# Experts 1 to 3 of an AdaLN block on eight cores: the first layers on h as seven block products in Strassen's way instead of eight

### Which function is being tuned?

```python
h = _layernorm(x) * (1 + ca) + sa
x = x + ga * attention(h)          # one head, band of 256 keys, no softmax, layer norm behind it
h = _layernorm(x) * (1 + cb) + sb
# feed-forward part: all four experts for every token, two of them weighted per token
e0 = jax.nn.silu(h @ sw_w1) * (h @ sw_w3) @ sw_w2                     # 1024 -> 4096 -> 1024
eq = h @ me_eq_w + me_eq_b
sym = (eq @ me_wv + me_bv) @ me_wo + me_bo
e1 = jax.nn.gelu(sym @ me_c1w + me_c1b) @ me_c2w + me_c2b             # 1024 -> 2048 -> 1024
syn = h @ ce_syn_w + ce_syn_b
attn = (syn @ ce_wv + ce_bv) @ ce_wo + ce_bo
h2 = _layer_norm(syn + attn, ce_n1g, ce_n1b)
ff = jax.nn.relu(h2 @ ce_f1w + ce_f1b) @ ce_f2w + ce_f2b
h2 = _layer_norm(h2 + ff, ce_n2g, ce_n2b)
e2 = h2 @ ce_gen_w + ce_gen_b
e3 = jax.nn.gelu(h @ ml_w1 + ml_b1) @ ml_w2 + ml_b2                   # 1024 -> 4096 -> 1024
x = x + gb * (rw[..., None] * gathered).sum(axis=2)                   # router's two of e0..e3
```

### What was edited?

The product of h (two halves of K by two halves of 512 tokens) with a 1024 x 256 slot of m2, m1 or ml1 (two halves of K by two of 128 outputs) is formed as a 2x2 block product with seven block products instead of eight, in Winograd's form. Each block product is 4 matmuls of 128x512. Four sums of h's blocks (S1 to S4) are formed once a quarter by DVE and lie in the parts of kring and vring that attention doesn't use. Four sums of the weights' blocks (T1 to T4) are formed by DVE in the ring in the first quarter; SyncE stores each slot with its sums (7 blocks) to DRAM, and the later quarters load that. A group of seven products uses four PSUM banks; ACT copies three partial results out of PSUM (into hA and stmp, idle by then), DVE adds them back to what PSUM holds, and ACT applies the function. The last product of a group is issued behind the second product of the next. The ring is now of 32 units of 512 columns: 8 a slot of the split kind in the first quarter, 7 later, 4 for all other slots. The applying of expert 2's norms moves from behind m1 and ml1 to behind c2 and ml2's first half, and gen moves behind ml2's first half.

```diff
@@ -30,8 +30,10 @@
 DC_CAPL, DC_CBPL, DC_GA, DC_GB, DC_GW, DC_GB2 = 0, 8, 16, 24, 32, 40
-NSLOT = 8
 SLOT = 2048
+UNIT = 512
+RING = 32
+NLOAD = 12
 STEPS = 48
...
@@ -174,6 +180,20 @@
         acc16 = accs[:, :].bitcast(BF16)
+        kflat = kring[:, :, :, :].rearrange("p s k t -> p (s k t)")
+        vflat = vring[:, :, :].rearrange("p s t -> p (s t)")
+        hflat = hA[:, :, :].rearrange("p k t -> p (k t)").bitcast(F32)
+        sflat = stmp[:, :, :].rearrange("p k t -> p (k t)").bitcast(F32)
+        def held(i):
+            return hflat[:, i * 512:(i + 1) * 512] if i < 4 else sflat[:, (i - 4) * 512:(i - 3) * 512]
+        def hsum(q, i):
+            pair = (q, q + 2)[i % 2] % 3
+            flat = (kflat, vflat)[i // 2]
+            return flat[:, pair * 2048:(pair + 1) * 2048].rearrange("p (kc t) -> p kc t", t=512)
         rrow, rrbf = wq[0:1, 0:8], stmp[0:1, 0, 0:8]
         bvrow, bvrbf = gtmp[0:1, :, :], grow[0:1, 0, :]
...
+        def put_in_ring(key):
+            q, nm, _ = key
+            n = 4 if nm not in SPLIT else 7 if q else 8
+            if cursor[1] + n > RING:
+                cursor[1] = 0
+            u = cursor[1]
+            place[key] = cursor[0], u
+            displaced[key] = sorted({k for k in holder[u:u + n] if k is not None},
+                                    key=lambda k: place[k][0])
+            holder[u:u + n] = [key] * n
+            cursor[0] += 1
+            cursor[1] += n
+            loads.append(key)
         def wview(key, n):
-            o = (ringpos.get(key, 0) % NSLOT) * SLOT
+            o = place.get(key, (0, 0))[1] * UNIT
             return wring[:, o:o + SLOT].rearrange("p (kc n) -> p kc n", n=n)
+        def wunit(key, block, count=1):
+            u = place.get(key, (0, 0))[1] + block - (1 if key[0] else 0)
+            return wring[:, u * UNIT:(u + count) * UNIT]
         def wsem(key):
-            return S[f"wslot{ringpos.get(key, 0) % NSLOT}"]
+            return S[f"wslot{place.get(key, (0, 0))[0] % NLOAD}"]
         def wcount(key):
-            return 16 * (ringpos.get(key, 0) // NSLOT + 1)
+            return 16 * (place.get(key, (0, 0))[0] // NLOAD + 1)
...
@@ -256,13 +308,26 @@
             def weights(key, n):
                 if C.counting:
-                    ringpos[key] = sum(1 for k in loads if k[1] not in WHOLE)
-                    loads.append(key)
+                    put_in_ring(key)
                 t.wait_ge(wsem(key), wcount(key))
                 return wview(key, n)
+            def split_weights(key):
+                weights(key, 256)
+                if key[0] == 0:
+                    t.wait_ge(S["dve"], C.at("dve", (key[1], "split", key[2], T4)))
             def release(key):
-                C.value["mm", ("slot", ringpos[key])] = C.now["mm"]
+                C.value["mm", ("slot", key)] = C.now["mm"]
+            late = []
+            def finish_late():
+                for last in late:
+                    last()
+                late.clear()
             def ahead(nm):
...
@@ -609,23 +675,63 @@
                     pass
...
-                project("m2", 8, hbuf, "act", 0, stats_behind("n1"))
-                project("m1", 16, hbuf, "act", 0, last_stat("n1"))
+                def split_project(nm, part, groups, stats):
+                    first = part * groups
+                    turn["F"] = 3
+                    low, high = hbuf[:, 0:4], hbuf[:, 4:8]
+                    for g in range(groups):
+                        key = (q, nm, part, g)
+                        slot = (q, nm, first + g)
+                        split_weights(slot)
+                        bank = g % 2
+                        def seven(name, p, block, moving, start, slot=slot, key=key):
+                            w = wunit(slot, block)
+                            for k in range(4):
+                                m = t.matmul(p[:], w[:, k * 128:(k + 1) * 128], moving[:, k, :],
+                                             start=start and k == 0, stop=k == 3,
+                                             skip_group_check=True)
+                            m.then_inc(S["mm"], C.sig("mm", key + (name,)))
+                        pz = claim(bank, key + ("z",))
+                        frees[bank] = "act", (q, nm, part, 2 * g + 1, 1)
+                        seven("P1", pz, B11, low[:, :, half(0)], True)
+                        if g == 0:
+                            t.wait_ge(S["dve"], C.at("dve", (q, "sum", 3)))
+                        pv = claim(2, key + ("v",))
+                        frees[2] = "dve", key + ("C12",)
+                        seven("P5", pv, T1, hsum(q, 0), True)
+                        finish_late()
+                        t.wait_ge(S["act"], C.at("act", key + ("p1",)))
+                        seven("P6", pz, T2, hsum(q, 1), False)
+                        t.wait_ge(S["act"], C.at("act", key + ("p5",)))
+                        seven("P3", pv, B22, hsum(q, 3), False)
+                        pw = claim(3, key + ("w",))
+                        frees[3] = "dve", key + ("C11",)
+                        seven("P2", pw, B21, high[:, :, half(0)], True)
+                        stats(g)
+                        t.wait_ge(S["act"], C.at("act", key + ("u2",)))
+                        seven("P7", pz, T3, hsum(q, 2), False)
+                        def last(seven=seven, pz=pz, key=key, slot=slot):
+                            t.wait_ge(S["dve"], C.at("dve", key + ("C22",)))
+                            seven("P4", pz, T4, high[:, :, half(1)], False)
+                            release(slot)
+                        late.append(last)
+                def stats_of(nm, ahead):
+                    def stats(g):
+                        if 0 <= g + ahead <= 3:
+                            norm_stat(nm, g + ahead)
+                    return stats
+                split_project("m2", 0, 4, stats_of("n1", -2))
+                split_project("m1", 0, 8, stats_of("n1", 2))
                 out_stage("c2", 0, ("act", "m1"))
...
+                def last_stat(g):
+                    if g == 0:
+                        norm_stat("n2", 3)
+                split_project("ml1", 0, 8, last_stat)
+                out_stage("ml2", 0, ("act", "ml1"))
                 t.wait_ge(S["dve"], C.at("dve", (q, "n2", "out", 7, 1)))
                 project("gen", 8, z, "dve", 0, nothing)
-                out_stage("ml2", 0, ("act", "ml1"))
-                project("ml1", 16, hbuf, "act", 8, nothing)
+                split_project("ml1", 1, 8, nothing)
                 out_stage("ml2", 1, ("act", "ml1"))
             for q in range(NQ):
...
+                def split_evac(nm, part, groups, out, func, bias, means_at):
+                    def hold(g, name, product, bank, tile):
+                        key = (q, nm, part, g)
+                        s.wait_ge(S["mm"], C.at("mm", key + (product,)))
+                        s.activation(held(3 * (g % 2) + tile), P[bank_of[key + (bank,)]][:],
+                                     AF.Copy).then_inc(S["act"], sig(key + (name,)))
+                    def summed(g, name, tile, c, n):
+                        s.wait_ge(S["dve"], C.at("dve", (q, nm, part, g, name)))
+                        s.activation(out[:, c, half(n)], held(3 * (g % 2) + tile), func,
+                                     bias=bias(c)).then_inc(S["act"], sig((q, nm, part, c, n)))
+                    def second_half(g):
+                        summed(g, "C22", 1, 2 * g, 1)
+                        key = (q, nm, part, g)
+                        s.wait_ge(S["mm"], C.at("mm", key + ("P4",)))
+                        s.activation(out[:, 2 * g + 1, half(1)], P[bank_of[key + ("z",)]][:], func,
+                                     bias=bias(2 * g + 1)).then_inc(
+                            S["act"], sig((q, nm, part, 2 * g + 1, 1)))
+                    for g in range(groups):
+                        hold(g, "p1", "P1", "z", 0)
+                        hold(g, "p5", "P5", "v", 1)
+                        for late in waiting:
+                            late()
+                        waiting.clear()
+                        hold(g, "u2", "P6", "z", 2)
+                        summed(g, "C12", 2, 2 * g, 0)
+                        summed(g, "C11", 0, 2 * g + 1, 0)
+                        if g in means_at:
+                            means(*means_at[g])
+                        waiting.append(lambda g=g: second_half(g))
+                waiting = []
+                def evac_waiting():
+                    for late in waiting:
+                        late()
+                    waiting.clear()
                 for part in range(2):
...
-                        evac((q, "m2", 0, fc, n), z[:, fc, half(n)], AF.Identity, b2c[:, fc:fc + 1])
-                for c in range(16):
-                    for n in range(2):
-                        evac((q, "m1", 0, c, n), u[:, c, half(n)], AF.Gelu, b1c[:, c:c + 1])
-                    norm("n1", c)
```

(203 more changed lines are left out.)

74 lines of the change are left out of this document (27 added, 47 removed).

### What does the profiler show before the change?

One profiled execution on the slowest core, in us unless ns is written; L12 is line 12 of the kernel. 1 busy time (PEld: TensorE's weight loads), 2 busy tenths in 40 slices (PEclk: granted clock), 3 DMA queues, 4 the chain that ended last, 5 costly groups with the idle time before them and its releaser, 6 DMA issues.

```text
span 4142.8 us, 54432 instructions; the slowest of 8 cores (4107.5 to 4142.8 us)
## 1 busy us (share of the span) xinstructions
PE 3995.9 (96%) x20052; PEld 1843.5 (44%) x20052; DVE 1361.1 (33%) x2601; ACT 1118.3 (27%) x1724; POOL 314.7 (8%) x598
## 2 busy tenths in 40 slices
PE   4969999999999999999999999999999999999999
PEld 2435444444444444444444444444444444444444
DVE  1313234253141325253142325253134223231342
ACT  2334323232222223232231223233230120032301
POOL 1000100000000000000000000000000000000000
PEclk8989999999999999999999999999999999999999
DMA  9775754534455545434444645433444644334443
GB/s 189 136 153 115 167 90 112 86 108 77 73 96 94 150 82 122 82 107 76 73 76 97 173 82 122 83 102 74 77 74 77 160 87 74 82 72 77 76 77 76
DMA packets 120876, 414.98 MB, mean 100 GB/s; under 512 B 11561, under 2 KB 20141, under 8 KB 117934
## 3 DMA queue, kind: packets, MB, share of 16 engines
q0 software_dynamic: 85536, 318.81, 42.9%
q1 hardware_dynamic: 32256, 83.89, 5.9%
q10 hardware_dynamic: 2830, 8.81, 0.7%
HBM read 637.97 MB, written 50.33 MB: 166 GB/s over the span
## 4 chain that ended last, share of the span: by engine, by line
PE 94%; DMA 5%; issue 0%; POOL 0%; DVE 0%; ACT 0%; DVEq 0%; POOLq 0%; ACTq 0%
PE p L279 53%; PE p L574 27%; PE p L643 5%; PE p L409 5%; DMA wring<-wv 2%; PE p L289 1%; PE p L288 1%; PE p L363 1%; DMA wring<-qT 1%; DMA wring<-eqT 1%; DMA wring<-m_sc 0%; DMA m_sc<-hbuf 0%; DMA wring<-cwo 0%; DMA wring<-w 0%; PE p L439 0%
## 5 line engine op out<-in xcount | busy, mean ns | idle before, releaser
L279 PE MATMUL p<-hbuf,wring 128*128 128x512 bf16 x7680 | 1693.7, 381 | 25.8 <-DMA wring<-w 23.4
L279 PEld LDWEIGHTS p<-hbuf,wring 128*128 128x128 bf16 x7680 | 749.3, 98 | 935.1 <-issue 47.5
L574 PE MATMUL p<-u,wring 128*128 128x512 bf16 x5120 | 1115.2, 379 | 0.0
L574 PEld LDWEIGHTS p<-u,wring 128*128 128x128 bf16 x5120 | 500.2, 98 | 604.9
L827 ACT ACTIVATE u<-p,vecs_s 128x512 bf16<-128x512 f32 x384 | 262.6, 687 | 925.5 <-PE p L279 925.5
L1258 DVE TENSOR_TENSOR u<-stmp,p 128x512 bf16<-128x512 bf16 x256 | 176.0, 688 | 785.7 <-PE p L279 703.7
L851 ACT ACTIVATE stmp<-p 128x512 bf16<-128x512 f32 x256 | 152.8, 597 | 733.3 <-PE p L279 718.1
L279 PE MATMUL p<-xz,wring 128*128 128x512 bf16 x1536 | 332.8, 379 | 0.0
L1141 DVE TENSOR_TENSOR gtmp<-p,grow 128x512 f32<-128x512 f32 x192 | 132.8, 692 | 534.3 <-PE p L574 530.4
L1144 DVE SCALAR_TENSOR_TENSOR gtmp<-p,vecs_s,grow 128x512 f32<-128x512 f32 x192 | 144.2, 751 | 467.7 <-PE p L574 354.4
L1123 DVE SCALAR_TENSOR_TENSOR acc<-gtmp,dcols,acc 128x512 f32<-128x512 f32 x384 | 283.3, 743 | 0.0
(11 more groups left out here) (157 smaller groups left out, 2204.9 us busy)
## 6 DMA issues: line engine op xcount, KB each, us to landing
wring<-w POOLq DMA_DIRECT2D x192, 512.0 KB, 7.2
wring<-ml POOLq DMA_DIRECT2D x128, 512.0 KB, 5.2
wring<-m_sc POOLq DMA_DIRECT2D x80, 512.0 KB, 3.7
wring<-f POOLq DMA_DIRECT2D x64, 512.0 KB, 5.2
wring<-c POOLq DMA_DIRECT2D x40, 512.0 KB, 5.3
xz<-x_fm SPq DMA_DIRECT2D x32, 512.0 KB, 7.0
wring<-wv POOLq DMA_DIRECT2D x32, 512.0 KB, 11.7
x_sc<-xz SPq DMA_DIRECT2D x8, 2048.0 KB, 7.5
```

What stands on the lines that cost most here:

```text
L279: m = t.matmul(p[:, cols], lhs(k), rhs(k), start=k == 0, stop=k == n - 1)
L574: m = t.matmul(p[:], w[:, k, :], u[:, k, half(n)], start=k == 0, stop=k == 15)
```

### How long did it take before?

| | us |
|---|---|
| three timed runs | 4134.8, 4571.9, 4934.5 (median 4571.9) |
| profiled execution, its own span (slowest core, core 4) | 4142.8 |
| spans of the eight cores in it | 4107.5 to 4142.8, granted clock 0.987 to 0.990 |
| busy: PE, DVE, ACT | 3995.9 (96%), 1361.1 (33%), 1118.3 (27%) |
| chain of waits that ended last | PE 94%, DMA 5% |
| DMA | 415 MB, mean 100 GB/s |

### What did the forecast say?

The prediction took the tensor engine, running matmuls without a gap, as the bound where the change acts. Its sum was 4135 - 97 + 5 (DVE) + 11 (store of h) + 8 (seams) = about 4062 us; it predicted 4060, range 4038 to 4105.

### Faster or slower?

Change in run time: -1.8%.

| | before | after |
|---|---|---|
| runs, us | 4134.8 to 4934.5 | 4062.4 to 4067.2, median 4065.0 |
| ratio to before | | 0.9822 (95%: 0.980 to 0.9843) |
| profiled execution, slowest core | 4142.8 | 4065.7 |
| spans of the eight cores | 4107.5 to 4142.8 | 4028.4 to 4065.7 |
| busy PE, DVE, ACT | 3995.9, 1361.1, 1118.3 | 3907.7, 1639.6, 1297.8 |

The median of before, 4571.9 us, can't be used as the base: some of its runs were disturbed, which the ratio leaves out; 4065.0 / 0.9822 = 4139 us is the level it goes by. The kernel is 1.8% faster.

What follows compares the result with a forecast made beforehand.

Steps and rivals of the forecast that it cites:

- 96.7 us on the path: m2, m1 and ml1: 448 matmuls fewer in four quarters at 0.216 us each, 96.7 us saved, all on the path.
- the hand-overs between the engines fit: Groups of seven products, 6.0 us: ACT's 4.5 us and DVE's 2.1 (1.7 more in first quarter) fit; bank gaps close, but enough.
- The strongest way to a slower end: Every group waits for TensorE, ACT and DVE hand-overs: 1.5 us in each of 112 groups, 168 us, time about 4210 us.
- the sum's own 24 us of losses: Losses added to 4135 - 97: 5 us for DVE in m2, 11 for the store of h, 8 at the seams.
- the 8 that the sum had for seams: Ring at the seams: four split slots, 24 us of work, against landings of 6 to 7 us; 8 us lost.
- DVE, overloaded, makes m2 of the first quarter lose 5 us: m2, first quarter: squares and pair sums bring DVE to 7.2 us a group against 6.0, so some 5 us are lost.
- the start of m2 waits 3.5 us for the store of h, 11 us in three quarters: Start of m2, first three quarters: ACT's copy into hA awaits h's store; third product waits some 3.5 us, about 11 in all.
- the ring of four slots is long enough: Ring of four split slots holds 24 us of work against an estimated 6 to 7 us landing for 896 KB.

Runs made afterwards that it cites:

- e0: Not a run: a kernel stage, with attention, ahead of m2 in each quarter; 454.9, 447.0, 439.8, 339.1 us on core 5 after the change.

### Why was the prediction right on the cause and the time, and wrong in two of its losses?

**The main cause.** The measured gain is 1.8% (ratio 0.9822, 0.980 to 0.9843), the profiled slowest core 4142.8 to 4065.7 us. The change takes one matmul in eight out of the first layers of experts 1 to 3 (m2, m1 and ml1), 448 on each core, from an engine that was busy back to back there. They are worth 0.216 us each, 96.8 us. In the last quarter, where nothing else comes in the way, the stretch from the start of m2 to the end of the last second layer fell from 504.9 to 482.5 us; with an eighth block product done again in each group it was 506.7 us and the kernel 0.3% slower than before (ratio 1.0031, 1.0012 to 1.0049). So the gain is the matmuls. Of the 77.1 us that the profiled slowest core lost, 71.0 lie in the stretches that the change touches, and 5.9 in parts in front of them that it leaves alone.

**The forecast of 4060 us** missed the measured 4065.0 us by 5, and its range of 4038 to 4105 held it. It split its chances almost evenly between faster by over 2% (0.46) and within 2% (0.47); the gain lies just inside 2% and is clear of no change. It started from the lowest run of before, 4135 us; the level that the ratio goes by is 4065.0 / 0.9822 = 4139 us, so the base was 4 us low.

**"96.7 us on the path"**, the price of the 448 matmuls, was right, as above.

**That the hand-overs between the engines fit** was right. ACT's copies out of PSUM took 0.60 us and DVE's additions to it 0.69, and inside the groups of seven block products the tensor engine waited for neither, but for the first group of a quarter (below); at the seams between layers it waited 0.2 to 0.7 us. The strongest way to a slower end that was named, 1.5 us of waiting in each of 112 groups, did not come. Its 4210 us was 4135 - 97 + 168 and left out the sum's own 24 us of losses. The seams cost 1.8 us a quarter (24.2 saved by count, 22.4 measured), 7 us in all, near the 8 that the sum had for seams, though it had them down to the ring.

**That DVE, overloaded, makes m2 of the first quarter lose 5 us** was wrong: this loss measured nothing. The forecast had 7.2 us of DVE work for a group of 6.0 us. Measured, with the columns us, busy (operations), granted clock, DMA share, GB/s:

```profile
894.00:901.00 7.00, 4.30 (x9) 1.00 0.71 264
901.00:908.00 7.00, 6.09 (x16) 1.00 0.61 225
908.00:914.00 6.00, 5.11 (x14) 1.00 0.46 163
```

This is DVE in m2, first quarter, core 5. At its fullest it is busy 6.1 of 7 us, and the tensor engine has no wait for it there. The forecast was wrong in three points. The squares and pair sums run behind three groups only. A group that carries them also carries four matmuls for the norm's statistics and lasts 6.9 us instead of 6.0, and most of DVE's operations of 0.42 us start 0.33 us apart (four squares took 1.42 us together). And being late costs nothing at once: the block product that needs DVE's last addition is issued two block products (1.7 us) after the one before the addition, which leaves about 0.8 us beyond the addition's 0.69 us and the signals. The forecast counted a load over 6.0 us as a loss, without that slack.

**That the start of m2 waits 3.5 us for the store of h, 11 us in three quarters,** was right in place and, on the slowest core, in sum, and wrong in what the sum is made of. There the waits were 1.6, 3.0 and 2.5 us, 7.1 in all, and m2 with m1 took 1.9, 4.9 and 4.1 us more than in the last quarter, 10.9 in all. The rest, 3.8 us, is nearly all the tensor engine's clock, which fell from full to half for some us behind the waits of 3.0 and 2.5 us. Six of the eight cores lost only 3.6 to 5.9 us in the three quarters, so the agreement with 11 is in part luck. With the first two copies put into a buffer that no store reads, waits and low clock both went (m2 and m1 took 75.6 to 76.5 us where it was 76.4 to 81.7).

**That the ring of four slots is long enough** held where slots are only read: the later quarters' 896 KB landed in 4.9 to 5.6 us (medians), and no block product waited for them. It failed in ml1's second half in the first quarter, where each slot is read, summed and written back: the sum had 8 us for seams and nothing for this. SyncE's order there, then the tensor engine's timeline, core 5:

```profile
1266.70 2.36 SPq L1595 DMA_DIRECT2D xz<-x_fm  x4
1269.16 43.73 SPq L1637 DMA_DIRECT2D ml_split<-wring  x8
```

```profile
1289.91 1.03 PE L695 MATMUL p<-vring,wring 128*128 128x512 bf16 x4
1295.98 1.86 PE L695 MATMUL p<-hbuf,wring 128*128 128x512 bf16 x4 [5.05 <-DVE wring L1339]
1297.64 1.75 PE L695 MATMUL p<-kring,wring 128*128 128x512 bf16 x4
```

Attention's x is loaded in front of the write-back, and the DMA engines are 96% busy for 60 us. One block product waited 2.0 to 10.2 us by core, 5.0 on the slowest, with half clock behind it: ml1's second half took 55.4 us there and 48.2 in the later quarters, 7 us lost. With the loads of x issued behind the stores this wait went on all eight cores, with the DMA engines still 90% busy. The forecast had taken the stores of the sums for free.

**What the sum left out** is the part of the kernel that the change leaves alone. e0 with attention took 439 to 455 us by core in each of the first three quarters, with waits for its weights. On the slowest core that was 7.9 us less after the change and setting up 2.0 us more. Why e0 differs from core to core was not tried and stays open; in most neighbouring pairs of cores one is short (440 to 443 us in the first quarter) and the other long (449 to 453). It decides what a repair is worth: with both losses taken away the stretches from m2 to a quarter's end came to 482.3 to 483.7 us on every core, 17 us less in sum on core 5, yet the kernel only went from 4065 to 4057 us, since the core that ends last is then the one with the longest e0.

So the terms on the slowest core were 96.8 us saved and 11, 7 (seams) and 7 (write-back) lost, against 97 saved and 11, 8 (seams) and 5 (DVE) lost in the forecast. That the totals meet is in part luck: a loss that did not come stood in for one that was not seen.

### What carries over to other kernels?

Where the tensor engine runs back to back, a matmul less was worth its full 0.216 us (128x512), with one or two block products (0.86 us each) between the end of a result that another engine must touch (0.60 to 0.69 us) and its next use. Look for the losses at the seams and in the first pass: a buffer that is borrowed waits for its owner's last store, and a ring slot that is written back is free only when the store, behind what was issued ahead of it, has landed. On several cores the metric is the slowest: a loss taken from all is worth less than it measures if another stage decides which core that is.

### What was not expected of the hardware?

A wait of 3.0 us cost 4.9: the granted clock stayed full for the matmuls right behind it, then fell to the half level (4 matmuls in 1.7 us where 0.86 is usual), a mean of 0.63 over 4 us. The length of the wait alone does not decide it. In the third quarter of the changed kernel core 5 waits 2.51 us and has the half clock at once, core 4 waits 2.70 us and keeps the full clock:

```profile
2756.87 1.86 PE L695 MATMUL p<-kring,wring 128*128 128x512 bf16 x4 [2.51 <-ACT hA L956]
2758.53 1.76 PE L695 MATMUL p<-vring,wring 128*128 128x512 bf16 x4
```

```profile
2740.45 1.02 PE L695 MATMUL p<-kring,wring 128*128 128x512 bf16 x4 [2.70 <-ACT hA L956]
2741.32 1.03 PE L695 MATMUL p<-vring,wring 128*128 128x512 bf16 x4
```

Behind a wait of 1.6 us (core 5, first quarter) the granted clock stayed at 1.00. And with the same program and data sizes, the stretch that waits for nothing from DRAM, the last quarter's from m2 on, took the same time to 0.1 us on all eight cores, while the stages that wait for weights from DRAM differed by up to 15 us.
